# Moving the first shift, the first normalising and the second statistics within an FFN block

## The chip, the cores and the metric

The kernel runs on one core of one Trainium2 chip. The metric is the device time of one execution in microseconds (us), of which several runs are taken and the median is compared.

## The reference

One transformer layer with adaptive layer norm on 16 batches of 256 tokens, 128 features each. First attention (16 heads), then the feed-forward part (FFN) that this case is about:

```python
h = _layernorm(x, axis=-1) * (1 + cb) + sb          # modulated per batch
x = x + gb * ffn(h)
# ffn(h):
xn = layernorm(h) * ln_g + ln_b
abel = gelu(xn @ aw1 + ab1) @ aw2 + ab2              # dense path, 128 -> 512 -> 128
nonabel = rotate(moe(xn))                            # 6 experts 128 -> 256 -> 128, top 2, weighted
gate = sigmoid(concat(abel, nonabel) @ gc_w + gc_b)
return h + abel * (1 - gate) + nonabel * gate
```

## The kernel before, in words

The attention stage comes first (up to about 307 us), then the FFN stage, which works on 8 blocks (`BLOCKS`) of 4 tiles of 128 tokens. The rotation is folded into the experts' second weights beforehand. A block has 16 chunks (`CHUNKS`) of 128 hidden features: chunks 0 to 3 are the dense path, each pair after them is one expert. For each chunk TensorE does the first layer (L1060, three matmuls of 512 columns, into one of two PSUM banks), ScalarE the Gelu (L722) into one of four buffers `hid`, and TensorE, one chunk later, the second layer (L1034, eight instructions in the trace for four matmuls).

Each engine runs its own program, written out by hand: a function `ffn(q, f, p)` is called for each block by `blocks` (L313), q the block's number, f a number that says which cases hold (0 for the first, 1 and 2 in a loop for the middle ones, 7 for the last, 8 for the finish), p the buffer. Inside it a loop over the chunks c issues the work of this block, and the work for the next block (q + 1) and the end of the one before (q - 1) is placed at fixed chunks, which the table `CHUNK` (L73) gives. The engines are bound only by semaphores, and each engine executes in its order: an instruction that waits holds all that is behind it.

The steps for the next block q + 1, in the order in which they need each other:

- `stats_x` (VectorE, chunk 0): mean and variance of the residual tiles, L1210 and L1215 through `four_stats`.
- `rstd_of(0)` (GpSimd): L462 and L464, the reciprocal root `rs`. GpSimd then goes on to `diff` (L570, L572) of the block before.
- `shift(0)` (VectorE, chunk 2): L1222, `nb`, minus mean times `rs`, 128x4 elements.
- `hat_x` (ScalarE, chunks 3 and 4, two tiles each): L630, the normalised tiles in `h2`.
- `front` (GpSimd): L478 and L480, the modulation with scale and shift from `mod_b`, over 128x512 elements. The rows of `mod_b` are fetched by SP (L405), the shifts one step ahead.
- `stats_h` (VectorE, chunk 6), the same statistics of `h2`; `rstd_of(1)` (GpSimd), L462 and L464 again; behind that GpSimd has L582, L586 and L588, the base of the output of block q.
- `shift(1)` (VectorE, chunk 8), L1222 again; `hat_h` (ScalarE, chunks 8 and 9), L630 again.
- the turn to columns (TensorE, chunk 10, L834), `xn_evac` (ScalarE, L623), `split_xn` (VectorE, L1235 and L1237), the logits (TensorE, L840), the ranking of the experts and their weights (VectorE, L1250 to L1285), the gates' turn (TensorE, chunk 15, L1040).

What ends the block before, q - 1: in chunk 1 VectorE adds its last expert (`add_expert`, L1363, which reads PSUM), then forms the gate logit of the expert path (`gate_logit(1)`, L1378, four pieces) and `zsum` (L1390). In chunk 2 it also evacuates the bias product (L1373). ScalarE takes the tanh in chunk 4 (L727). VectorE mixes in chunk 4: `gmix` (L1418) and four L1423, which write `y_out`; SP stores it (L423). For block q itself VectorE evacuates the dense path in chunk 5 (L1429), adds expert e in chunk 7 + 2e (L1363), and forms the dense logit in chunk 10 (L1378).

The change touches the table `CHUNK` (L73) and the `ffn` functions of ScalarE (L716) and VectorE (L1381).

Of the kernel before, what the change touches and what calls it, by code (L numbers as in the profile page):

```python
# [55 lines left out]
BLOCKS = TILES // BT  # L56
# [16 lines left out]
CHUNK = dict(  # L73

    xn_turn=10, logits=11, gates_turn=15, biases=1,

    mix_tanh=4, x_hat=3, h_hat=8, xn_evac=10, gate_tanh=13,

    x_stats=0, weigh0=1, x_shift=2, mix=4, gates_evac0=3, dense_logit=10, h_stats=6, biases_evac0=7, h_shift=8,
    xn_split=11, rank=12, weigh=13, gates_evac=15, biases_evac=2,  # L80
)

# [19 lines left out]
def build(nc, a, out):  # L102
    with ExitStack() as ctx:
# [489 lines left out]
        def _(act):  # L593
# [40 lines left out]
            def hat_x(q1, r, halves):  # L634
                act_hat(0, q1, halves, lambda t: x_keep[:, bass.ds(BT * q1 + t, 1), :].rearrange("p o e -> p (o e)"), lambda t: h2[:, r, t, :], x_hat_ok)
# [79 lines left out]

            def ffn(q, f, p):  # L716
                front = 0 <= f + 1 < BLOCKS
                for c in range(CHUNKS):
                    if 0 <= f < BLOCKS:
                        need(act, layer2_done, CHUNKS * q + c - 3)  # L720
                        act.wait_ge(layer1_done, CHUNKS * q + c + 1)
                        act.activation(hid[:, c % 4, :], smax_bank[c % 2][:], ACT.Gelu, bias=b1c[:, c:c + 1]).then_inc(gelu_ok, 1)  # L722
                    if f == 0 and c == 0:
                        gate_tanh(0)
                    if c == CHUNK["mix_tanh"] and 0 <= f - 1 < BLOCKS:
                        act.wait_ge(mix_logit_ok, q)
                        act.activation(gth[:], zsum[:], ACT.Tanh, scale=0.5, bias=gcb_half[:]).then_inc(mix_tanh_ok, 1)  # L727
                    if c in (CHUNK["x_hat"], CHUNK["x_hat"] + 1) and front:
                        need(act, base_ok, q)
                        hat_x(q + 1, 1 - p, (c - CHUNK["x_hat"],))  # L730
                    if c in (CHUNK["h_hat"], CHUNK["h_hat"] + 1) and front:
                        act.wait_ge(h2_ok, q + 2)
                        act.wait_ge(xn_turned, q + 1)
                        hat_h(q + 1, 1 - p, (c - CHUNK["h_hat"],))
                    if c == CHUNK["xn_evac"] and front:
                        xn_evac(q + 1, mx)
                    if c == CHUNK["gate_tanh"] and front:
                        gate_tanh(q + 1)
                    if f == 0:

                        if c == 0:
                            o_evac(BATCH - 1, 1)
                        if c == 3:
                            o_turn(BATCH - 1)
# [365 lines left out]
        def _(dve):  # L1110
# [107 lines left out]
            def shift(k, q1):  # L1218

                dve.wait_ge(ffn_rstd_ok, 2 * q1 + k + 1)  # L1220
                need(dve, (x_hat_ok, xn_ok)[k], q1)
                dve.scalar_tensor_tensor(out=nb2[:, k], in0=mv2[:, k, :, 0], scalar=-1.0, in1=rs2[:, k],  # L1222
                                         op0=ALU.mult, op1=ALU.mult).then_inc(shift_ok, 1)
# [157 lines left out]
            def ffn(q, f, p):  # L1381
                for c in range(CHUNKS):
                    if c == 1 and 0 <= f - 1 < BLOCKS:
                        add_expert(q - 1, 1 - p, EXPERTS - 1)

                        dve.wait_ge(acc_ok, EXPERTS * q)
                        gate_logit(1, acc[:, 1 - p]).then_inc(mix_steps, 1)
                        dve.wait_ge(mix_steps, 2 * q - 1)
                        dve.wait_ge(dense_logit_ok, q)
                        dve.tensor_tensor(zsum[:], zpart[:, 0], zpart[:, 1], ALU.add).then_inc(mix_logit_ok, 1)  # L1390
                    if f == 0:
                        if c in (0, 1):
                            for k in (2 * c, 2 * c + 1):
                                dve.wait_ge(ew2_rot_done, k + 1)
                                if k < 3:
                                    dve.tensor_copy(ew2_rot[:, 4 * k:4 * k + 4, :], st_bank[k % 2][:].rearrange("p (c j) -> p c j", c=4)).then_inc(ew2_rot_ok, 1)
                                else:
                                    dve.wait_ge(diag_steps, 8)
                                    dve.tensor_tensor(eb2_rot[:], st_bank[1][:, 0:EMB].rearrange("p (o e) -> p o e", o=1).to_broadcast([P, BT, EMB]),
                                                      diag[:], ALU.mult).then_inc(eb2_steps, 1)  # L1400
                                    dve.wait_ge(eb2_steps, 1)
                                    dve.tensor_copy(eb2_parts[:], eb2_rot[:]).then_inc(eb2_steps, 1)
                                    dve.wait_ge(eb2_steps, 2)
                                    dve.tensor_tensor(eb2_parts[64:P], eb2_rot[64:P], eb2_parts[64:P].bitcast(F32), ALU.subtract).then_inc(ew2_rot_ok, 1)
                            if c == 0:
                                normalise(BATCH - 1, 1, mx)
                        if c == 6:
                            add_attention(BATCH - 1)
                    if f == 0:
                        if c == CHUNK["weigh0"]:  # L1410
                            weigh_experts(0, 0)
                        if c == CHUNK["gates_evac0"]:
                            take_gates(0)
                        if c == CHUNK["biases_evac0"]:
                            take_biases(0, 0)
                    if c == CHUNK["mix"] and 0 <= f - 1 < BLOCKS:
                        dve.wait_ge(mix_tanh_ok, q)
                        dve.tensor_scalar(gmix[:], gth[:], 0.5, 0.5, ALU.mult, ALU.add).then_inc(mix_steps, 1)  # L1418
                        dve.wait_ge(mix_steps, 2 * q)
                        dve.wait_ge(diff_ok, q)  # L1420
                        dve.wait_ge(base_ok, q)
                        for t in range(BT):
                            last = dve.scalar_tensor_tensor(out=y_out[:, 1 - p, t, :], in0=diff[:, t, :], scalar=gmix[:, t:t + 1],  # L1423
                                                            in1=y_out[:, 1 - p, t, :], op0=ALU.mult, op1=ALU.add)
                        last.then_inc(y_fin, 1)
                    if 0 <= f < BLOCKS:
                        if c == 5:
                            dve.wait_ge(layer2_done, CHUNKS * q + ACH)
                            dve.tensor_tensor(abel[:, p], pv_bank[0][:].rearrange("p (t e) -> p t e", t=BT),  # L1429
                                              ab2b.rearrange("p (o e) -> p o e", o=1).to_broadcast([P, BT, EMB]), ALU.add).then_inc(abel_ok, 1)  # L1430
                        if c >= 7 and c % 2 == 1:
                            add_expert(q, p, (c - 7) // 2)
                        if c == CHUNK["dense_logit"]:
                            dve.wait_ge(abel_ok, q + 1)
                            gate_logit(0, abel[:, p]).then_inc(dense_logit_ok, 1)
                    if 0 <= f + 1 < BLOCKS:
                        if c == CHUNK["x_stats"]:
                            stats_x(q + 1)
                        if c == CHUNK["x_shift"]:
                            shift(0, q + 1)  # L1440
                        if c == CHUNK["h_stats"]:
                            stats_h(q + 1, 1 - p)
                        if c == CHUNK["h_shift"]:
                            shift(1, q + 1)
                        if c == CHUNK["xn_split"]:
                            split_xn(q + 1, 1 - p)
                        if c == CHUNK["rank"]:
                            rank_experts(q + 1, my)
                        if c == CHUNK["weigh"]:
                            weigh_experts(q + 1, 1 - p)  # L1450
                        if c == CHUNK["gates_evac"]:
                            take_gates(q + 1)
                    if 0 < f < BLOCKS and c == CHUNK["biases_evac"]:
                        take_biases(q, p)
# [42 lines left out]
```

## Time and profile before

| | |
|---|---|
| median of 3 runs | 540.59 us (540.43 to 540.59) |
| profiled execution, own time | 544.38 us |
| its span, first to last instruction | 542.7 us |
| TensorE busy (matmuls) | 504.0 us, 93% |
| VectorE busy | 433.4 us, 80% |
| ScalarE busy | 313.6 us, 58% |
| GpSimd busy | 217.7 us, 40% |
| mean granted TensorE clock | 0.965 |

All times in the rows are of this profiled execution, counted from its first instruction. In the rows PE is TensorE, PEld its weight loads, DVE VectorE, ACT ScalarE, POOL GpSimd. A tile's name is the program's where there is one; buffers that share storage carry the name of the storage: `prob` also stands for `hid`, `abel` and `y_out`, `rot` for `diff`, `v_blocks` for `xn_tok`, `xn_t` and `acc`, `smax`, `st`, `pv`, `mx` and `my` are PSUM banks. A number in brackets at the end of a row is the time for which the engine stood idle ahead of it, and what released it.

### The profile page before, as it was taken

What the parts mean: (1) busy time and instruction counts of PE and PEld (TensorE: products, weight loads), DVE (VectorE), ACT (ScalarE), POOL (GpSimd) and SP (SyncE); (2) the same over time, 40 slices, a digit from 0 to 9 for tenths busy, and PEclk for the clock granted to TensorE, in tenths of its full rate; (3) what the DMA queues carried; (4) which work ended last, traced back from release to release, by engine and by line L of the source; (5) the groups of instructions that cost most, each with busy time, mean ns of one, the idle gap of its engine ahead of it and who ended that gap; (6) DMA issues with size and microseconds to landing.
All of it is one profiled execution on the core that took longest, in us unless ns stands there. A gap on an engine that the chain in (4) does not pass through costs nothing.

```text
span 542.7 us, 13749 instructions
## 1 busy us (share of the span) xinstructions
PE 504.0 (93%) x4259; PEld 396.5 (73%) x4259; DVE 433.4 (80%) x1203; ACT 313.6 (58%) x647; POOL 217.7 (40%) x335
## 2 busy tenths in 40 slices
PE   2489999999999999999999999999999999999993
PEld 1357766676666676666666789989898989898992
DVE  7755888888888888888897369798989888888754
ACT  1121567778877778777875545555555555555441
POOL 7751254443344433334243042525343433435222
PEclk9866999999999999999997999999999999999997
DMA  7730333322233333333202000101101020101000
GB/s 223 252 92 2 89 81 72 92 70 73 72 88 89 89 89 86 83 88 72 59 14 62 0 1 1 40 10 26 26 16 32 0 48 0 48 0 29 1 21 19
DMA packets 33654, 30.66 MB, mean 56 GB/s; under 512 B 3223, under 2 KB 32452, under 8 KB 33492
## 3 DMA queue, kind: packets, MB, share of 16 engines
q1 hardware_dynamic: 33620, 30.23, 20.5%
q8 instruction: 18, 0.29, 0.2%
q14 instruction: 16, 0.13, 0.1%
HBM read 10.78 MB, written 2.14 MB: 24 GB/s over the span
## 4 chain that ended last, share of the span: by engine, by line
PE 75%; DVE 11%; POOL 5%; issue 3%; ACT 3%; DMA 1%; SPq 0%; DVEq 0%; ACTq 0%; POOLq 0%
PE smax L868 16%; PE pv L778 11%; PE st L1034 11%; PE smax L1060 10%; PE mx L917 3%; PE pv L1034 3%; PE pv L828 3%; PE pv L817 2%; PE my L925 2%; PE st L874 2%; DVE row_max L1294 2%; POOL h L478 2%; DVE st L1210 1%; DVE nb L1222 1%; POOL h L480 1%
## 5 line engine op out<-in xcount | busy, mean ns | idle before, releaser
L1294 DVE TENSOR_REDUCE row_max<-smax 128x2 f32<-128x512 f32 x256 | 165.3, 684 | 30.4 <-PE smax L868 29.9
L652 ACT ACTIVATE prob<-st 128x512 f32<-128x512 f32 x256 | 140.2, 589 | 54.8 <-PE st L874 54.1
L722 ACT ACTIVATE prob<-smax,vec_cols 128x512 f32<-128x512 f32 x128 | 87.7, 685 | 93.7 <-PE smax L1060 93.2
L1060 PE MATMUL smax<-stacks 128*128 128x512 f32 x384 | 119.7, 420 | 0.0
L1034 PEld LDWEIGHTS st<-ew_rot,prob 128*128 128x128 f32 x768 | 99.8, 191 | 15.6 <-ACT prob L722 7.8
L868 PE MATMUL smax<-stacks 60*128 60x256 f32 x512 | 104.9, 318 | 2.8 <-DVE row_max L1294 2.1
L1034 PE MATMUL st<-ew_rot,prob 128*128 128x128 f32 x768 | 101.8, 275 | 4.8 <-ACT prob L722 4.8
L868 PEld LDWEIGHTS smax<-stacks 60*128 60x128 f32 x512 | 73.3, 190 | 44.0 <-DVE row_max L1294 21.8
L874 PE MATMUL st<-stacks 62*128 62x256 f32 x512 | 102.8, 314 | 0.8 <-ACT prob L652 0.8
L874 PEld LDWEIGHTS st<-stacks 62*128 62x128 f32 x512 | 71.4, 186 | 2.8 <-ACT prob L652 1.2
L778 PE MATMUL pv<-prob,v_blocks 128*32 128x256 f32 x1024 | 69.2, 388 | 0.0
L1060 PEld LDWEIGHTS smax<-stacks 128*128 128x128 f32 x384 | 63.5, 190 | 6.0
L1363 DVE SCALAR_TENSOR_TENSOR v_blocks<-st,w_gate,v_blocks 128x128 f32<-128x128 f32 x192 | 53.9, 341 | 11.9 <-PE st L1034 11.4
L778 PEld LDWEIGHTS pv<-prob,v_blocks 128*32 128x32 f32 x1024 | 26.9, 110 | 20.2 <-issue 0.8
L462 POOL TENSOR_SCALAR ve<-mv 128x4 f32<-128x4 f32 x16 | 3.7, 229 | 85.9 <-DVE mv L1215 85.9
L547 POOL TENSOR_TENSOR wo_gated<-w_attn,gate_b 128x128 f32<-128x128 f32 x16 | 7.3, 457 | 73.0 <-PE mx L800 57.6
L1034 PEld LDWEIGHTS pv<-w_ffn,prob 128*128 128x128 f32 x256 | 33.5, 191 | 2.7
L1034 PE MATMUL pv<-w_ffn,prob 128*128 128x128 f32 x256 | 33.7, 274 | 0.0
L495 POOL TENSOR_SCALAR var_eps<-mv 128x2 f32<-128x2 f32 x17 | 3.7, 220 | 63.6 <-DVE mv L1313 63.5
L917 PE MATMUL mx<-h_t,w_attn 128*128 128x256 f32 x64 | 20.8, 454 | 1.3 <-ACT h_t L657 1.3
L657 ACT ACTIVATE h_t<-mx,mod_t 128x256 f32<-128x256 f32 x16 | 9.0, 564 | 22.2 <-PE mx L907 22.2
L570 POOL TENSOR_TENSOR rot<-v_blocks,prob 128x512 f32<-128x512 f32 x8 | 11.0, 1370 | 25.4 <-DVE v_blocks L1363 25.4
(215 smaller groups left out, 795.2 us busy)
## 6 DMA issues: line engine op xcount, KB each, us to landing
stacks<-qk_parts SPq DMA_DIRECT2D x128, 128.0 KB, 2.5
w_ffn<-in_w_ffn SPq DMA_DIRECT2D x1, 2051.0 KB, 16.7
gate_b<-mod_dram SPq DMA_DIRECT2D x16, 128.0 KB, 2.9
mod_b<-mod_dram SPq DMA_DIRECT2D x16, 128.0 KB, 2.9
out<-prob SPq DMA_DIRECT2D x8, 256.0 KB, 2.3
stacks<-max_rows SPq DMA_DIRECT2D x64, 8.0 KB
mod_b<-mod_dram SPq DMA_DIRECT2D x16, 64.0 KB, 3.2
w_attn<-in_w_attn SPq DMA_DIRECT2D x1, 768.0 KB, 4.9
```

Source lines behind the costliest of these rows:

```text
L570: pool.tensor_tensor(diff[:], acc[:, 1 - p], abel[:, 1 - p], ALU.subtract).then_inc(diff1, 1)
L652: act.activation(prob[:, n % 8, :], st_bank[n % 2][:], ACT.Exp, scale=SCALE).then_inc(exp_done, 1)
L722: act.activation(hid[:, c % 4, :], smax_bank[c % 2][:], ACT.Gelu, bias=b1c[:, c:c + 1]).then_inc(gelu_ok, 1)
L778: last = pe.matmul(pv_bank[r][VW * j:VW * (j + 1), 0:SEQ], v_blocks[:, u, t, 8 * r + 2 * j + i, :], prob[:, (4 * g + j) % 8, SEQ * t:SEQ * ...
L828: last = pe.matmul(pv_bank[1][:, P * g:P * (g + 1)], gen_t[:, g, :], (rot if k else ident4)[:, g, :], start=True, stop=True)
L868: return pe.matmul(smax_bank[n % 2][:, SEQ * t:SEQ * (t + 1)], q_stack[row:row + TERMS, un, m, P * t:P * (t + 1)], k_stack[row:row + TERMS ...
L874: return pe.matmul(st_bank[n % 2][:, SEQ * t:SEQ * (t + 1)], k_stack[row:row + TERMS + 2, u, m, P * t:P * (t + 1)], q_stack[row:row + TERM ...
L917: last = pe.matmul(mx[:, SEQ * i:SEQ * (i + 1)], w, h_t[:], start=True, stop=True)
L1034: last = pe.matmul(bank[:, EMB * t:EMB * (t + 1)], hid[:, c % 4, P * t:P * (t + 1)], w, start=first and t == 0, stop=final, skip_group_che ...
L1060: last = pe.matmul(smax_bank[c % 2][:], w1_parts[:, wi, P * c:P * (c + 1)], xn_parts[:, p, xi, :], start=i == 0, stop=i == 2)
L1294: dve.tensor_reduce(row_max[:, (u + 1) % 2, place(n, u + 1)[2], :], smax_bank[n % 2][:].rearrange("p (t k) -> p t k", t=TPB), AX_X, ALU.ma ...
L1363: last = dve.scalar_tensor_tensor(out=acc[:, p, t, :], in0=st_bank[e % 2][:, EMB * t:EMB * (t + 1)], scalar=w_gate[:, p, t, e:e + 1], in1= ...
```

## The change

For the middle blocks (f from 1 to 6) `shift(0)` is issued in chunk 1, ahead of the gate logit of the block before, and no longer in chunk 2; `hat_x` is in chunks 2 and 3 instead of 3 and 4; `stats_h` is in chunk 4, behind the mixing, instead of chunk 6; `shift(1)` is in chunk 7, behind expert 0, instead of chunk 8. In the first block (f = 0) all stay where they were. No operation is added or removed.

```diff
-    mix_tanh=4, x_hat=3, h_hat=8, xn_evac=10, gate_tanh=13,
+    mix_tanh=4, x_hat=2, h_hat=8, xn_evac=10, gate_tanh=13,
-    x_stats=0, weigh0=1, x_shift=2, mix=4, gates_evac0=3, dense_logit=10, h_stats=6, biases_evac0=7, h_shift=8,
+    x_stats=0, weigh0=1, x_shift=2, mix=4, gates_evac0=3, dense_logit=10, h_stats=4, biases_evac0=7, h_shift=7,
...
             def ffn(q, f, p):
                 front = 0 <= f + 1 < BLOCKS
+                x_hat = CHUNK["x_hat"] + (f == 0)
                 for c in range(CHUNKS):
...
-                    if c in (CHUNK["x_hat"], CHUNK["x_hat"] + 1) and front:
+                    if c in (x_hat, x_hat + 1) and front:
                         need(act, base_ok, q)
-                        hat_x(q + 1, 1 - p, (c - CHUNK["x_hat"],))
+                        hat_x(q + 1, 1 - p, (c - x_hat,))
...
                     if c == 1 and 0 <= f - 1 < BLOCKS:
                         add_expert(q - 1, 1 - p, EXPERTS - 1)
+                        if f < BLOCKS - 1:
+                            shift(0, q + 1)
 
                         dve.wait_ge(acc_ok, EXPERTS * q)
                         gate_logit(1, acc[:, 1 - p]).then_inc(mix_steps, 1)
...
-                        if c == CHUNK["x_shift"]:
+                        if f == 0 and c == CHUNK["x_shift"]:
                             shift(0, q + 1)
-                        if c == CHUNK["h_stats"]:
+                        if c == CHUNK["h_stats"] + 2 * (f == 0):
                             stats_h(q + 1, 1 - p)
-                        if c == CHUNK["h_shift"]:
+                        if c == CHUNK["h_shift"] + (f == 0):
                             shift(1, q + 1)
```

## Rows read from the trace of the kernel before

**Rows 1.** The page's part 1, busy time of each engine.
```profile
PE 504.0 (93%) x4259; PEld 396.5 (73%) x4259; DVE 433.4 (80%) x1203; ACT 313.6 (58%) x647; POOL 217.7 (40%) x335
```
**Rows 2.** Busy time by stretches: middle block, us, engines, clock, DMA share, GB/s.
```profile
395.19:423.34 28.15, 27.32 (x192) 24.86 (x191) 24.55 (x91) 14.83 (x27) 11.70 (x11) 1.00 0.09 23
```
**Rows 3.** Waits over five middle blocks: total us, times, longest.
```profile
PE st L1034 <- ACT prob L722: 4.0, 5, 0.8
```
**Rows 4.** Time line of ScalarE, middle block: start, duration, instruction.
```profile
398.60 0.69 ACT L722 ACTIVATE prob<-smax,vec_cols 128x512 f32<-128x512 f32 x1 [1.14 <-PE smax L1060]
...
401.04 0.88 ACT L630 ACTIVATE h<-x_keep,nb,rs 128x128 f32 x2 [0.17 <-DVE nb L1222]
...
402.40 0.29 ACT L727 ACTIVATE gth<-zsum,gcb_half 128x4 f32<-128x4 f32 x1
...
408.12 0.69 ACT L722 ACTIVATE prob<-smax,vec_cols 128x512 f32<-128x512 f32 x1 [0.90 <-PE smax L1060]
410.58 0.88 ACT L630 ACTIVATE v_blocks<-h,nb,rs 128x128 f32<-128x128 f32 x2 [1.77 <-DVE nb L1222]
411.36 0.67 ACT L722 ACTIVATE prob<-smax,vec_cols 128x512 f32<-128x512 f32 x1
```
**Rows 5.** Time line of TensorE and its weight loads, middle block.
```profile
401.34 1.09 PEld L1034 LDWEIGHTS pv<-w_ffn,prob 128*128 128x128 f32 x8
...
412.08 0.97 PEld L1034 LDWEIGHTS st<-ew_rot,prob 128*128 128x128 f32 x8 [1.26 <-ACT prob L722]
412.08 1.16 PE L1034 MATMUL st<-ew_rot,prob 128*128 128x128 f32 x8 [0.82 <-ACT prob L722]
```
**Rows 6.** Time line of VectorE, middle block.
```profile
396.45 1.13 DVE L1363 SCALAR_TENSOR_TENSOR v_blocks<-st,w_gate,v_blocks 128x128 f32<-128x128 f32 x4
...
399.65 1.19 DVE L1390 TENSOR_TENSOR zsum<-zpart 128x4 f32<-128x4 f32 x1
400.76 0.15 DVE L1222 SCALAR_TENSOR_TENSOR nb<-mv,rs 128x4 f32<-128x4 f32 x1
...
402.92 2.17 DVE L1423 SCALAR_TENSOR_TENSOR prob<-rot,gmix,prob 128x128 f32<-128x128 f32 x4
405.01 0.68 DVE L1429 TENSOR_TENSOR prob<-pv,bcast 128x512 f32<-128x512 f32 x1
406.34 0.87 DVE L1210 BATCH_NORM_STATS2 st<-h 128x6 f32<-128x128 f32 x4 [0.65 <-POOL h L480]
407.36 0.38 DVE L1215 BATCH_NORM_AGGREGATE mv<-st 128x2 f32<-128x6 f32 x4 [0.15 <-DVE st L1210]
...
409.31 1.23 DVE L1222 SCALAR_TENSOR_TENSOR nb<-mv,rs 128x4 f32<-128x4 f32 x1 [0.54 <-POOL rs L464]
410.46 1.11 DVE L1363 SCALAR_TENSOR_TENSOR v_blocks<-st,w_gate,v_blocks 128x128 f32<-128x128 f32 x4
```
**Rows 7.** Time line of GpSimd, middle block.
```profile
397.03 1.04 POOL L464 TENSOR_TENSOR rs<-ve,nh 128x4 f32<-128x4 f32 x1
398.04 1.41 POOL L570 TENSOR_TENSOR rot<-v_blocks,prob 128x512 f32<-128x512 f32 x1
399.53 1.28 POOL L572 TENSOR_TENSOR rot<-rot,mod_b 128x512 f32<-128x512 f32 x1
403.53 1.41 POOL L478 TENSOR_TENSOR h<-h,mod_b 128x512 f32<-128x512 f32 x1 [2.71 <-ACT h L630]
...
409.25 1.27 POOL L582 TENSOR_TENSOR prob<-prob,h 128x512 f32<-128x512 f32 x1
```
**Rows 8.** The instructions of L1195: ns, minimum, median and maximum, first and last start.
```profile
L1195 DVE TENSOR_SCALAR todo<-gscale,due_below x16: 219/221/4415, 74.3 to 285.4; 128x4 f32<-128x4 f32 x16
```
**Rows 9.** Time line of GpSimd around that last L1195 (285.44).
```profile
285.29 4.53 POOL L541 TENSOR_TENSOR stacks<-w_ffn,stacks 128x2048 fp32r<-128x2048 f32 x1
```
**Rows 10.** Chain that ended last, middle block: start, us that the piece adds.
```profile
414.37 0.89 PE st L1034 x8
```
**Rows 11.** Time line of GpSimd, block 2.
```profile
368.46 1.04 POOL L464 TENSOR_TENSOR rs<-ve,nh 128x4 f32<-128x4 f32 x1
```

## The prediction

> **What bounds the kernel now.** I read the busy shares of the page first. Over the whole span TensorE is busy for 93%, VectorE for 80%, ScalarE for 58% and GpSimd for 40% [rows 1]. An average over stages doesn't say what an edit in one stage is worth, so the second view is the table by stretches, with one stretch for a whole FFN block. A middle block (395.19 to 423.34) takes 28.15 us, of which TensorE's matmuls fill 27.32 at granted clock 1.00 [rows 2]. The stage is bound by TensorE, and what can be won is what it stands idle, some 0.8 us a block. The third view, the waits over five such blocks, names what it waits for: matmul L1034 waits for the Gelu L722, 5 times, 4.0 us in total, 0.8 at the longest [rows 3]. Nothing else stops TensorE there.
>
> The fourth view is the time line of the middle block, engine by engine. The Gelu of chunk 8 starts at 408.12. ScalarE's next work is `hat_h` (L630), which waits 1.77 for `nb` (L1222) and starts at 410.58; the Gelu of chunk 9 is queued behind it and starts at 411.36 [rows 4], where the rhythm of 1.59 would have put it at 409.71. TensorE needs it for the second layer of chunk 9: the weight load of L1034 starts at 412.08 after 1.26 idle, the matmul after 0.82 idle [rows 5]. A Gelu that is late by 1.65 costs the load 1.26, so about 0.4 of lateness is free.
>
> Why `nb` is late is the point of the trace. It is released by GpSimd's `rs`, is issued at 409.31 and takes 1.23, until 410.54, though the same instruction takes 0.15 at 400.76 [rows 6]. GpSimd's next instruction, L582, started at 409.25 and ends at 410.52 [rows 7]. A VectorE instruction on operands in SBUF, issued just after a GpSimd tensor-tensor started, stands still until that one ends. `zsum` does the same (399.65, 1.19) under L572, and a tensor-scalar (L1195) that takes 0.221 took 4.415 once [rows 8], under GpSimd's L541 of 4.53 [rows 9]. VectorE instructions that read PSUM are not held: four of L1363 take 1.11 beside L582 and its successor [rows 6].
>
> What a block loses: the 0.82 of idle time and the filling of the pipeline behind it. The eight matmuls after the wait take 1.16 [rows 5], where the chain of waits has 0.89 for eight such in the rhythm [rows 10]: 0.27. **That is 1.09 a block.** The edit holds for blocks 1 to 6, so at most 6 x 1.09 = 6.5 us can be won.
>
> **The change part by part,** in the times of the middle block.
>
> *First shift.* The first statistics stay where they are, and GpSimd's L464 for them still ends at 398.07. VectorE is free of the last expert at 397.58, so `shift(0)` in front of the gate logit waits 0.5 for it and is issued at about 398.10. GpSimd's `diff` (L570) starts at 398.04 [rows 7], the order of issue of 409.25 and 409.31 again, so I price `nb` as held until L570 ends: at 1.28 unhindered that is 399.32, `nb` at 399.34, against 400.91 now, 1.57 sooner. The four logit pieces go behind it: the first fits into the gap of 0.08 between L570 and L572, L572 (from 399.40, 1.42) holds the second until 400.97, and the last two and `zsum` end near 401.55 instead of 400.84. The reader of `zsum` is the tanh at 402.40 [rows 4]: 0.85 of cover, so this costs nothing; with the cover gone each us would be one of the Gelus behind the tanh. The bias evacuation L1373 moves to 401.5 to 402.2, still ahead of `gmix`.
>
> *First normalising.* The first half follows the Gelu of chunk 2 (398.60) and starts at 399.34 + 0.13 = 399.47 (0.13 from 400.91 to 401.04). The Gelu of chunk 3 comes 0.79 after it, at 400.26 instead of 400.18; its reader's load starts at 401.34 [rows 5], so that lies in the free 0.4. The second half runs from 400.83 to 401.70, and the front L478 starts at 401.78 instead of 403.53; GpSimd is idle from 400.82. No DMA is moved: SP sent the shifts of `mod_b` in the step before, and the store waits for the mixing as it did.
>
> *The mixing* now lies under L478 and L480. L478 runs 401.78 to 403.06. `gmix`, issued at 402.71, is a tensor-scalar, and by [rows 8] it is held, to about 403.08. The first L1423 (403.12) and L480 (403.14) then race. If GpSimd is first, L480 ends at 404.42 and the four L1423 at 405.37; if VectorE is first, L480 ends at 404.56 and the four at about 405.25. Now they end at 405.09 [rows 6]. Their readers, the store and the next block's `diff`, are far off.
>
> That race is where the Trainium skill can be weighed. SBUF — State Buffer, section Who interferes with whom, says that of a VectorE instruction with two SBUF inputs and a GpSimd one that reads SBUF, the first to issue takes the shared pair whole and the other blocks. [Rows 6 and 7] agree, 1.23 against 0.15 for `nb`. By it alone the mixing wins its gap and the statistics start 0.1 earlier, 0.5 us less in the sum.
>
> *Second statistics and shift.* `stats_h` behind the mixing starts at 405.3 instead of 406.34, 1.04 sooner, takes its 1.40 and ends at 406.70; GpSimd's L462 and L464 for it, 1.55 as now, end at 408.25, and L582 starts at 408.21. The dense evacuation L1429 slips behind it, from 405.69 to 407.3; L582 reads it 0.9 later, so it is covered. Expert 0 then runs 407.3 to 408.4. `shift(1)`, in chunk 7 but behind expert 0, is issued at 408.35, after L582 began, and is held to 409.51. `hat_h` starts at 409.55, the Gelu of chunk 9 at 410.33, and its reader's load at 411.05 where it wanted 410.82. **The 1.26 of idle time shrinks to 0.23**, which I count as 0.15 of the block (between nothing and 0.25). In four of the six blocks L464 for x ends 0.4 sooner in the block (block 2: 369.50, with its first Gelu at 367.05) [rows 11], which takes 0.05 of that away: 0.10.
>
> The sum: 6.5 - 2 x 0.15 - 4 x 0.10 = 5.8 us. The profiled execution took 544.38 with a span of 542.7, the median is 540.59; the wait is the same in each block, so I take the difference off the median: **534.8 us**. Bounds: 6.5 if nothing is left, with 0.3 of spread 533.8; 4.8 if 0.25 and the hand-overs that I took as 0.04 to 0.13 are each a little longer.
>
> **The rivals.** (a) *The second wait remains in part.* Behind the race everything hangs in a row: mixing, statistics, `rs`, L582. If L478 starts late, or the mixing is held a third time, `nb` gains 0.5 instead of 1.03: 3 us saved, 537.6, with 2 to 4.8 about it. For it: two holds follow each other within 2 us there. Against: each hold seen ends with one GpSimd instruction.
>
> (b) *Slower: the first shift loses both gaps.* If `nb(0)` is held by L570 and again by L572, it ends at 400.74. ScalarE then stands in chunk 2, the Gelu of chunk 3 starts at 401.66 and ends at 402.33, and TensorE's load waits 1.04 at 401.34; in the blocks with the earlier L464, 0.6. The front starts near 403.2, the mixing loses both its gaps, and about 0.56 is left at chunk 9. That is 1.6 in two blocks and 1.18 in four against 1.09 now: 2 x 0.5 + 4 x 0.1 = 1.4 slower, 542.0. It is decided by whether `nb` is through at 399.7, where the free 0.4 is used up. Against it: nothing held in [rows 6] waits for a second GpSimd instruction.
>
> (c) *No change: VectorE sets the block.* It is busy for 24.55 of 28.15 [rows 2]. If its chain from the split to the gates doesn't come forward, TensorE waits at the gates' turn (L1040) for what it won, 540.6. Against it: expert 1, the dense logit and expert 2 start behind `nb` and come forward with it.
>
> **How the numbers follow.** The forecast has 0.62, (a) 0.20, (b) 0.10, (c) 0.08. Faster by over 0.2% (1.1 us, about what a measurement of this kernel can tell from no change) takes the forecast, (a) and a little of (c): 0.83; same 0.08; slower 0.09. The range goes from 533.8 to the weak end of (a), 2 us saved, 538.6, and leaves out (b) and (c), 0.18.
>
> **What would show it.** Right: `nb(0)` held once, for about 1.25, and ending 4.1 after the block's first Gelu; L478 at 6.6 after it; `nb(1)` ending at 14.3 instead of 15.35; TensorE's waits for L722 near 0.1 a block; blocks of 27.2 us. Wrong: a wait of TensorE in chunk 3, `nb(0)` of over 2 us, `nb(1)` still ending near 15, or a wait of TensorE for VectorE.

## The result, and the profile after

Measured against 16 runs of the kernel before, the three of the table above among them, the changed kernel takes 0.9926 of its time (95% interval 0.9901 to 0.9952). On the 540.59 us of before that is 4.0 us less, between 2.6 and 5.4, or 536.6 us; the forecast was 5.8 less, 534.8. The medians of all 16 runs of each are 546.32 and 538.45, which is 7.9 apart. The ratio leaves out, for each kernel by itself, the runs more than 1.5% above its fastest, and that is not even-handed here: it drops the 546.30 and 546.34 of the kernel before and keeps the six runs of the changed kernel from 538.16 to 539.86, which with 6.4 us added (what the trace shows below) are their like, so a part of the distance from 4.0 to 6.4 can come from this alone. The profiled execution has a span of 530.9 us where the one before had 542.7, and an own time of 532.6 against 544.38. So three numbers stand side by side, 4.0, 5.8 and 11.8, and the trace tells what each of them holds.

First the stage that was changed. Busy time by stretches, from the first Gelu of block 1 to that of block 7: length of the stretch, then matmuls, weight loads, VectorE, ScalarE, GpSimd, granted clock, DMA share, GB/s. The kernel before:

```profile
338.89:507.77 168.88, 164.10 (x1143) 149.26 (x1142) 144.64 (x527) 89.22 (x163) 70.57 (x66) 1.00 0.09 22
```

The same six blocks, and the middle block (block 3), in the changed kernel:

```profile
333.45:495.96 162.51, 162.51 (x1143) 149.38 (x1142) 145.85 (x527) 89.61 (x162) 68.82 (x66) 1.00 0.09 23
387.59:414.69 27.10, 27.10 (x192) 24.86 (x191) 24.78 (x91) 14.93 (x27) 11.47 (x11) 1.00 0.10 24
```

The blocks are 168.88 - 162.51 = 6.37 us shorter, 1.06 each, and TensorE's matmuls fill them from end to end, where 27.32 of 28.15 was filled [rows 2]. The waits over the six blocks of the changed kernel (total us, times, longest) have no wait of a matmul left, where there were 0.8 us a block [rows 3]:

```profile
POOL h L478 <- ACT h L630: 7.8, 6, 1.5
...
ACT v_blocks L630 <- DVE nb L1223: 4.0, 6, 0.7
...
PEld st L1035 <- ACT prob L723: 0.5, 3, 0.2
```

Now the middle block's time line. Its first Gelu is at 387.59 here and at 395.19 before, so 7.60 is to be added for a comparison with [rows 4 to 7]. ScalarE:

```profile
391.00 0.69 ACT L723 ACTIVATE prob<-smax,vec_cols 128x512 f32<-128x512 f32 x1 [1.14 <-PE smax L1061]
391.88 0.88 ACT L630 ACTIVATE h<-x_keep,nb,rs 128x128 f32 x2 [0.19 <-DVE nb L1223]
392.67 0.67 ACT L723 ACTIVATE prob<-smax,vec_cols 128x512 f32<-128x512 f32 x1
...
394.76 0.29 ACT L728 ACTIVATE gth<-zsum,gcb_half 128x4 f32<-128x4 f32 x1
...
400.52 0.69 ACT L723 ACTIVATE prob<-smax,vec_cols 128x512 f32<-128x512 f32 x1 [0.90 <-PE smax L1061]
401.92 0.88 ACT L630 ACTIVATE v_blocks<-h,nb,rs 128x128 f32<-128x128 f32 x2 [0.71 <-DVE nb L1223]
402.70 0.67 ACT L723 ACTIVATE prob<-smax,vec_cols 128x512 f32<-128x512 f32 x1
```

`hat_h` waits 0.71 where it waited 1.77 [rows 4], and the Gelu of chunk 9 starts 15.11 us after the block's first instead of 16.17. VectorE:

```profile
390.51 1.24 DVE L1223 SCALAR_TENSOR_TENSOR nb<-mv,rs 128x4 f32<-128x4 f32 x1 [0.53 <-POOL rs L464]
...
393.70 0.16 DVE L1393 TENSOR_TENSOR zsum<-zpart 128x4 f32<-128x4 f32 x1
...
395.07 0.41 DVE L1421 TENSOR_SCALAR gmix<-gth 128x4 f32<-128x4 f32 x1 [0.61 <-ACT gth L728]
395.52 2.23 DVE L1426 SCALAR_TENSOR_TENSOR prob<-rot,gmix,prob 128x128 f32<-128x128 f32 x4
397.68 0.86 DVE L1211 BATCH_NORM_STATS2 st<-h 128x6 f32<-128x128 f32 x4
398.69 0.38 DVE L1216 BATCH_NORM_AGGREGATE mv<-st 128x2 f32<-128x6 f32 x4 [0.15 <-DVE st L1211]
...
400.64 1.24 DVE L1223 SCALAR_TENSOR_TENSOR nb<-mv,rs 128x4 f32<-128x4 f32 x1
```

GpSimd:

```profile
390.45 1.28 POOL L570 TENSOR_TENSOR rot<-v_blocks,prob 128x512 f32<-128x512 f32 x1
391.81 1.28 POOL L572 TENSOR_TENSOR rot<-rot,mod_b 128x512 f32<-128x512 f32 x1
394.18 1.28 POOL L478 TENSOR_TENSOR h<-h,mod_b 128x512 f32<-128x512 f32 x1 [1.09 <-ACT h L630]
395.54 1.28 POOL L480 TENSOR_TENSOR h<-h,mod_b 128x512 f32<-128x512 f32 x1
...
400.58 1.28 POOL L582 TENSOR_TENSOR prob<-prob,h 128x512 f32<-128x512 f32 x1
```

Both `nb` are held now: the first under L570 (390.51 to 391.75, L570 ends at 391.73), the second under L582 as before, but 1.06 sooner in the block (400.64 + 1.24 - 387.59 = 14.29 against 15.35). `gmix` takes 0.41 instead of 0.17, and the mixing is held under L480. TensorE at chunk 9, weight load and matmul:

```profile
403.42 0.97 PEld L1035 LDWEIGHTS st<-ew_rot,prob 128*128 128x128 f32 x8 [0.20 <-ACT prob L723]
...
403.50 1.08 PE L1035 MATMUL st<-ew_rot,prob 128*128 128x128 f32 x8
```

The load is 0.20 late instead of 1.26 [rows 5], and the matmul behind it isn't late at all.

**What else is in the 11.8.** Of the 11.8 us between the two spans 6.4 lie in the blocks. The other 5.4 lie ahead of the first Gelu of block 0, at 307.12 before and at 301.67 after, where no instruction was changed. The clock column points to the cause. The kernel before, from 20 to 60 us and from 280 to 310:

```profile
20.00:60.00 40.00, 32.91 (x139) 24.32 (x140) 24.19 (x64) 9.21 (x22) 15.83 (x26) 0.70 0.31 83
...
280.00:310.00 30.00, 28.61 (x236) 20.73 (x235) 16.64 (x37) 18.59 (x40) 8.27 (x8) 0.89 0.10 29
```

The changed kernel:

```profile
20.00:60.00 40.00, 32.47 (x168) 24.05 (x168) 27.59 (x72) 11.91 (x28) 17.92 (x30) 0.87 0.31 85
...
280.00:310.00 30.00, 28.16 (x227) 21.02 (x225) 17.88 (x48) 16.04 (x31) 8.19 (x9) 0.94 0.10 28
```

The same changed kernel, profiled once more (experiment `again`):

```profile
20.00:60.00 40.00, 32.99 (x136) 24.41 (x138) 24.19 (x64) 9.22 (x22) 15.83 (x26) 0.66 0.31 82
...
280.00:310.00 30.00, 28.62 (x225) 19.93 (x224) 15.83 (x36) 18.40 (x39) 8.68 (x8) 0.83 0.11 29
```

Two executions of one kernel have a granted clock of 0.87 and 0.66 in the first stretch and of 0.94 and 0.83 in the second; their first Gelu is at 301.67 and 309.01, their spans are 530.9 and 538.2, and the difference of 7.3 us is all there. One profile warns against reading the clock column alone. It is that of `nb1_first`, an experiment below, whose first Gelu is at 307.74:

```profile
20.00:60.00 40.00, 33.15 (x136) 24.42 (x136) 23.87 (x63) 9.24 (x22) 15.87 (x26) 1.00 0.30 81
```

TensorE got through the same 136 matmul instructions as in `again`, at a stated clock of 1.00 instead of 0.66. The two profiles of the changed kernel are apart as their clocks are, but this one is late with no low clock recorded in that stretch, so the clock as the cause of the spread is likely, and not shown for every execution. The times of all runs spread likewise, from 537.2 to 556.5 for the kernel before and from 532.6 to 549.4 for the changed one, which is more than the effect.

### The profile page after: what moved, and what is told of

The parts are those of the page before. It is cut to its first block, busy times and chain, and to the rows that moved or that the text cites. A ratio compares the mean times of both kernels' runs of the same rounds, so it can differ in the third digit from the quotient of the medians.

```text
span 530.9 us, 13749 instructions
## 1 busy us (share of the span) xinstructions
PE 496.5 (94%) x4259; PEld 392.1 (74%) x4259; DVE 433.2 (82%) x1203; ACT 314.1 (59%) x647; POOL 216.3 (41%) x335
## 4 chain that ended last, share of the span: by engine, by line
PE 89%; DVE 7%; DMA 1%; issue 1%; ACT 1%; POOL 0%; SPq 0%; DVEq 0%; POOLq 0%; ACTq 0%
PE smax L1061 17%; PE st L1035 16%; PE smax L869 16%; PE pv L779 11%; PE pv L1035 5%; PE mx L918 3%; PE pv L818 3%; PE pv L829 2%; PE my L926 2%; PE st L875 2%; DVE row_max L1295 2%; PE mx L801 1%; PE pv L812 1%; DMA w_attn<-in_w_attn 1%; PE my L787 1%
## 5 line engine op out<-in xcount | busy, mean ns | idle before, releaser
L1035 PEld LDWEIGHTS st<-ew_rot,prob 128*128 128x128 f32 x768 | 99.9, 191 | 9.1 <-ACT prob L723 1.0
L869 PE MATMUL smax<-stacks 60*128 60x256 f32 x512 | 103.5, 314 | 2.8 <-DVE row_max L1295 2.1
L869 PEld LDWEIGHTS smax<-stacks 60*128 60x128 f32 x512 | 72.0, 187 | 43.1 <-DVE row_max L1295 21.3
L1035 PE MATMUL st<-ew_rot,prob 128*128 128x128 f32 x768 | 101.2, 275 | 0.0
L1364 DVE SCALAR_TENSOR_TENSOR v_blocks<-st,w_gate,v_blocks 128x128 f32<-128x128 f32 x192 | 53.8, 341 | 11.8 <-PE st L1035 11.4
L1035 PEld LDWEIGHTS pv<-w_ffn,prob 128*128 128x128 f32 x256 | 33.5, 191 | 2.7
L1035 PE MATMUL pv<-w_ffn,prob 128*128 128x128 f32 x256 | 33.7, 274 | 0.0
L570 POOL TENSOR_TENSOR rot<-v_blocks,prob 128x512 f32<-128x512 f32 x8 | 10.5, 1308 | 25.4 <-DVE v_blocks L1364 25.4
```

Source lines behind the costliest of these rows:

```text
L869: return pe.matmul(smax_bank[n % 2][:, SEQ * t:SEQ * (t + 1)], q_stack[row:row + TERMS, un, m, P * t:P * (t + 1)], k_stack[row:row + TERMS ...
L1035: last = pe.matmul(bank[:, EMB * t:EMB * (t + 1)], hid[:, c % 4, P * t:P * (t + 1)], w, start=first and t == 0, stop=final, skip_group_che ...
L1364: last = dve.scalar_tensor_tensor(out=acc[:, p, t, :], in0=st_bank[e % 2][:, EMB * t:EMB * (t + 1)], scalar=w_gate[:, p, t, e:e + 1], in1= ...
```

## The experiments

In what follows "the six blocks" is the time from the first Gelu of block 1 to that of block 7 in the profile, 168.88 before and 162.51 after. It was the same to within 0.02 us in the three profiles of the changed kernel. The timed ratios are given with it. `again`, `first_only`, `second_only` and `hat_only` are timed against the same runs of the kernel before, and so are `again2` and the three experiments with added waits.

**The changed kernel again,** twice.

> The changed kernel once more, to settle the size. If the gain is only what TensorE no longer waits in blocks 1 to 6, the six blocks are 6.4 us shorter in the profile (27.1 instead of 28.15 each) and the timed ratio is 0.988. If the busier TensorE gets a lower granted clock in return, the blocks in the profile keep 27.1 us but the ratio stays near 0.993 and the changed kernel's runs show a lower mean clock than the profile's 0.983.

> The changed kernel a third time, beside the three of this call: ratio 0.988 if only the wait counts, 0.993 if the clock takes a part back.

Timed: 0.995 (0.9895 to 1.0004) and 0.9882 (0.9759 to 1.0006). The six blocks of the first:

```profile
340.80:503.32 162.52, 162.52 (x1143) 149.38 (x1142) 145.87 (x527) 89.57 (x162) 68.82 (x66) 1.00 0.09 23
```

The six blocks are the same again, at clock 1.00 throughout, so the shorter blocks don't cost any clock in the blocks themselves. A gain of 6.4 on 540.6 us would be a ratio of 0.9882. The interval of the second repeat holds it, that of the first repeat (from 0.9895) and that of the first result (from 0.9901) don't. The medians of all runs, on the other hand, differ by 7.9, 5.6 and 11.4 us in the three comparisons. So the timing alone doesn't tell how much of the 6.4 arrives in the whole kernel. The traces say more: in all eleven profiles of this case what lies behind the first Gelu of block 7 takes 34.86 to 34.94 us, and block 0 takes 31.76 to 31.79 in nine and 32.8 in two. Beside the six blocks it is the time up to the first Gelu of block 1 that differs. Whether the clock in the attention stage has anything to do with the FFN's order wasn't tried; no instruction of that stage is changed.

**The first part alone:** shift ahead of the gate logit and `hat_x` in chunks 2 and 3; statistics and second shift as before.

```diff
-    x_stats=0, weigh0=1, x_shift=2, mix=4, gates_evac0=3, dense_logit=10, h_stats=4, biases_evac0=7, h_shift=7,
+    x_stats=0, weigh0=1, x_shift=2, mix=4, gates_evac0=3, dense_logit=10, h_stats=6, biases_evac0=7, h_shift=8,
...
-                        if c == CHUNK["h_stats"] + 2 * (f == 0):
+                        if c == CHUNK["h_stats"]:
...
-                        if c == CHUNK["h_shift"] + (f == 0):
+                        if c == CHUNK["h_shift"]:
```

> Shift in front of the gate logit and first normalising a chunk sooner, second statistics and shift left where they were. By the chain that I worked out (mixing held until 405.4, dense evacuation in front of the statistics) the statistics start at 406.0 instead of 406.34, nb of h comes 0.3 us sooner, each block is 0.3 us shorter: 1.9 us, ratio 0.9965. If the two parts are worth the same and simply add, it is 3.2 us, ratio 0.994.

Its six runs, from 538.38 to 553.50, are too few for a ratio (the medians are 550.14 and 546.13). The six blocks, and `hat_h` in block 3 (first Gelu at 399.92):

```profile
344.65:510.63 165.98, 164.13 (x1143) 149.27 (x1142) 146.27 (x527) 89.55 (x162) 68.81 (x66) 1.00 0.09 23
```

```profile
414.85 0.88 ACT L630 ACTIVATE v_blocks<-h,nb,rs 128x128 f32<-128x128 f32 x2 [1.31 <-DVE nb L1223]
```

2.9 us shorter, 0.48 a block, where the chain said 0.3 and the simple sum 0.5. The number alone is nearer to the sum, but the time line speaks for the chain: the front is as early as in the full change (L478 6.58 after the first Gelu), and the statistics start at 10.67 instead of 10.09, because they stand behind the dense evacuation. I had put them at 10.8. The second `nb` ends at 14.89 instead of 15.35, and these 0.46 are what the block gains.

**The second part alone:** `stats_h` in chunk 4 and the shift in chunk 7, for blocks 1 to 6.

```diff
-    x_stats=0, weigh0=1, x_shift=2, mix=4, gates_evac0=3, dense_logit=10, h_stats=6, biases_evac0=7, h_shift=8,
+    x_stats=0, weigh0=1, x_shift=2, mix=4, gates_evac0=3, dense_logit=10, h_stats=4, biases_evac0=7, h_shift=7,
...
-                        if c == CHUNK["h_stats"]:
+                        if c == CHUNK["h_stats"] + 2 * (f == 0):
...
-                        if c == CHUNK["h_shift"]:
+                        if c == CHUNK["h_shift"] + (f == 0):
```

> Second statistics behind the mixing and second shift in chunk 7 alone. The statistics wait for the front, which ends at 406.30 as before, so they start at 406.34 and nb of h comes at 410.54 as before; VectorE waits 1.2 us more in front of the dense evacuation and expert 0 ends near 409.5, where TensorE wants its bank at 409.28: no gain, 0 to 0.25 us a block lost, ratio 1.000 to 1.003. If the parts simply add, 3.2 us faster, ratio 0.994.

Timed 0.9976 (0.9925 to 1.0027). The six blocks, and the statistics in block 3 (first Gelu at 390.90):

```profile
334.65:503.59 168.94, 164.10 (x1143) 148.99 (x1142) 144.29 (x527) 89.34 (x162) 70.56 (x66) 1.00 0.08 22
```

```profile
402.07 0.87 DVE L1210 BATCH_NORM_STATS2 st<-h 128x6 f32<-128x128 f32 x4 [1.25 <-POOL h L480]
```

Nothing gained: 0.06 us more. VectorE waits 1.25 for the front where it waited 0.65 [rows 6], and starts the statistics at the same place, 11.17. The parts give 2.9 and 0 alone and 6.4 together, so they don't add: the second one removes a queue, which pays only once what it waits for is early.

**The normalising alone,** a chunk sooner (`x_hat = 2 + (f == 0)`) with the shift left in chunk 2.

```diff
-    mix_tanh=4, x_hat=3, h_hat=8, xn_evac=10, gate_tanh=13,
+    mix_tanh=4, x_hat=2, h_hat=8, xn_evac=10, gate_tanh=13,
...
+                x_hat = CHUNK["x_hat"] + (f == 0)
...
-                    if c in (CHUNK["x_hat"], CHUNK["x_hat"] + 1) and front:
+                    if c in (x_hat, x_hat + 1) and front:
...
-                        hat_x(q + 1, 1 - p, (c - CHUNK["x_hat"],))
+                        hat_x(q + 1, 1 - p, (c - x_hat,))
```

> First normalising a chunk sooner with the shift left in chunk 2. ScalarE stands in chunk 2 until nb at 400.91, the Gelu of chunk 3 starts at 401.83 instead of 400.18, and with 0.4 us of lateness free TensorE waits about 1.1 us more in each of six blocks (2.2 us instead of 1.1 in all): 6 us slower, ratio 1.011. If ScalarE's order costs nothing as long as its sum of work is small (it is busy for 53% of the block), no change.

Timed 1.0141 (1.0076 to 1.0206), slower. The six blocks, the waits of TensorE in them, and `hat_x` in block 3 (first Gelu at 405.17):

```profile
347.20:521.61 174.41, 165.74 (x1143) 148.79 (x1142) 147.04 (x527) 88.88 (x162) 69.77 (x66) 1.00 0.09 21
```

```profile
PE st L1035 <- ACT prob L723: 5.1, 6, 0.9
PE pv L1035 <- ACT prob L723: 3.6, 6, 0.8
```

```profile
411.03 0.88 ACT L630 ACTIVATE h<-x_keep,nb,rs 128x128 f32 x2 [1.76 <-DVE nb L1223]
```

5.5 us longer. There are two waits a block now, the old one at chunk 9 (`st`) and a new one at chunk 3 (`pv`, the dense path's bank), and the old one isn't a bit smaller. The earlier shift is what makes the earlier normalising possible.

**The hold taken away in the kernel before:** GpSimd starts L582 only after `nb` of h. Nothing is moved.

```diff
+                    if 0 < f < BLOCKS - 1:
+                        pool.wait_ge(shift_ok, 2 * q + 4)
                     pool.wait_ge(abel_ok, q + 1)
```

> The kernel before, with one wait added: in blocks 1 to 6 GpSimd starts L582 only when nb of h is done. If GpSimd's running tensor-tensor is what holds nb, nb takes 0.15 instead of 1.23 and ends near 409.47 instead of 410.54, the Gelu of chunk 9 comes at 410.3 and the blocks are about 1.0 us shorter, 6 us in all, ratio 0.989: as much as the whole change. If nb is slow for a reason of its own (its semaphore, its operands), nothing changes.

Timed 0.9876 (0.9772 to 0.9979). The six blocks, and in block 3 (first Gelu at 393.62) `nb` on VectorE and GpSimd's base, which is L584 in this kernel:

```profile
339.50:501.98 162.48, 162.48 (x1143) 149.27 (x1142) 138.69 (x527) 89.22 (x162) 70.90 (x66) 1.00 0.09 23
```

```profile
407.76 0.16 DVE L1224 SCALAR_TENSOR_TENSOR nb<-mv,rs 128x4 f32<-128x4 f32 x1 [0.54 <-POOL rs L464]
```

```profile
408.19 1.28 POOL L584 TENSOR_TENSOR prob<-prob,h 128x512 f32<-128x512 f32 x1 [0.46 <-DVE nb L1224]
```

The same instruction, at the same place, released by the same `rs`: 0.16 instead of 1.23. GpSimd's running tensor-tensor was the whole of it, and one wait of GpSimd, which cost it 0.46 of idle time, is worth what the change is worth: 6.4 us.

**The same wait in the changed kernel,** and then also one ahead of L570 for the first shift (`pool.wait_ge(shift_ok, 2 * q + 3)`).

> The changed kernel with the same wait: nb of h ends 1.1 us sooner still (12.0 us after the first Gelu instead of 13.9 to 14.3). If TensorE is now the bound, nothing is left to win and the blocks stay at 27.1 us, within 0.3 us of the changed kernel in all. If a part of the wait in chunk 9 still stood, up to 0.1 us a block more.

> The changed kernel with GpSimd waiting for both shifts before L570 and L582: the first nb takes 0.15 and ends 1.1 us sooner too, which wants the first half of the normalising no sooner than the Gelu of chunk 2 allows, so blocks of 27.1 us again. If the hold of the first shift costs TensorE anything, the blocks with the loop's branch (3 and 5) lose the 0.03 to 0.08 us by which the Gelu of chunk 3 is late.

Timed 0.9879 (0.9762 to 0.9996) and 0.9841 (0.9769 to 0.9913). The six blocks of the one and of the other:

```profile
339.27:501.73 162.46, 162.46 (x1143) 149.73 (x1142) 143.43 (x527) 90.71 (x162) 69.77 (x66) 1.00 0.09 23
```

```profile
350.76:513.22 162.46, 162.46 (x1143) 149.74 (x1142) 143.00 (x527) 90.82 (x163) 71.10 (x66) 1.00 0.09 23
```

162.46 both times, 0.05 below the change. With `nb` free by another 1.1 us nothing more comes: the blocks are at what TensorE's own work takes. None of these versions is faster than the change by an amount that can be told.

**The slower rival's place:** the changed kernel with the first shift held back until L572 is done.

```diff
                         if f < BLOCKS - 1:
+                            dve.wait_ge(diff_ok, q)
                             shift(0, q + 1)
```

> The changed kernel with the first shift held back until L572 is done, the place of the slower rival. nb of x should end 5.2 us after the block's first Gelu (5.6 in blocks 3 and 5) instead of 3.7 and 4.2. By the 0.4 us of free lateness in chunk 3, the Gelu of chunk 3 is late by 0.9 and 1.3 and TensorE loses 0.5 and 0.9 there. The rival added another 0.56 at chunk 9, which makes blocks of 28.2 and 28.6. By the profile of the changed kernel, in which the mixing lost both gaps and chunk 9 still lost nothing, I now expect less there, since chunk 9 moves back with TensorE: blocks of 27.6 to 27.9 and 28.0 to 28.2, so faster than the kernel before in the first case (168.9 us for the six blocks becomes 166 to 168) and slower in the second (170).

Timed 1.0082 (1.0039 to 1.0124), slower. The six blocks, and in block 3 (first Gelu at 391.38) the first shift and both normalisings:

```profile
334.79:505.14 170.35, 165.64 (x1143) 148.75 (x1142) 134.79 (x527) 88.85 (x162) 68.83 (x66) 1.00 0.09 22
```

```profile
396.90 0.16 DVE L1223 SCALAR_TENSOR_TENSOR nb<-mv,rs 128x4 f32<-128x4 f32 x1 [3.14 <-POOL rot L572]
```

```profile
397.20 0.88 ACT L630 ACTIVATE h<-x_keep,nb,rs 128x128 f32 x2 [1.73 <-DVE nb L1223]
...
407.25 0.88 ACT L630 ACTIVATE v_blocks<-h,nb,rs 128x128 f32<-128x128 f32 x2 [1.20 <-DVE nb L1223]
```

170.35 is 1.5 us more than before. The prediction had priced this rival at 1.4 more; what I wrote later, ahead of this run, was that it might well be faster than before, with blocks of 27.6 to 27.9, and that fell: the blocks took 28.20 and more. `hat_h` still waits 1.20 here, against 0.71 in the changed kernel, so the rest at chunk 9 doesn't move back with TensorE: the mixing and the front are late by more than TensorE is (the second `nb` ends 15.83 after the block's first Gelu instead of 14.29, the Gelu of chunk 8 starts at 13.98 instead of 12.93).

## Why the prediction was right or wrong

*What bounds the stage, and what can be won:* the sum is right, its parts are not. I put the loss at 1.09 a block, 0.82 of idle time and 0.27 of filling; a middle block without any wait, as in `after_both_first`, is 28.15 - 27.07 = 1.08 shorter. But the 0.27 set 1.16, a duration from the time line, against 0.89, what the chain view adds for a piece. By the time line alone eight in the rhythm take 1.05. TensorE before the wait, in the kernel before:

```profile
409.50 1.05 PE L1034 MATMUL st<-ew_rot,prob 128*128 128x128 f32 x8
410.31 0.94 PE L1060 MATMUL smax<-stacks 128*128 128x512 f32 x3
```

In the rhythm of 1.59 the next L1034 would have started at 411.09, and it started at 412.08: 0.99 late. The idle column has 0.82 since it counts from the end of L1060. What follows it starts 1.00 later (413.08), where in the changed kernel it is 0.92 (403.50 to 404.42): 0.08. So 0.99 and 0.08, and that 0.82 and 0.27 came to nearly the same is luck.

*The hold of VectorE by GpSimd:* right where it sets the block, and shown by the one-wait experiment. The first `nb` was held once, for 1.24, and ended 4.16 after the block's first Gelu (4.1 was written); `zsum` ended at 6.27 (6.36), ahead of the tanh; the statistics started at 10.09 (10.11); the second `nb` ended at 14.29 (14.3). The rule as I wrote it, any VectorE instruction on operands in SBUF under any GpSimd tensor-tensor, is too wide. L464 is a tensor-tensor too (397.03 to 398.07, [rows 7]), and in the kernel before the first logit piece took its usual time under it, while the fourth was held under L570:

```profile
397.61 0.29 DVE L1378 CUSTOM_DVE_ANT_0 gen_t<-v_blocks,bcast 128x128 f32<-128x128 f32 x1
...
398.25 1.35 DVE L1378 CUSTOM_DVE_ANT_0 gen_t<-v_blocks,bcast 128x128 f32<-128x128 f32 x1
```

What is shown are holds by the 128x512 instructions and by L541; under the 128x4 one there was none. Why is open.

*The race of the mixing with L480:* I gave both outcomes. `gmix` was held to 395.48, the first L1426 is stamped 395.52 and L480 395.54, and GpSimd won: L480 took its bare 1.28 and the four L1426 took 2.23. The rule of the Trainium skill (SBUF — State Buffer, section Who interferes with whom), that the first to issue takes the pair, would by these stamps have given it to VectorE. The lock agrees with both `nb` here and not with the logit piece that ran under L464; who is first is not to be read from stamps that differ by 0.02.

*What is left at chunk 9:* mis-sized. I turned 0.23 us of lateness of the weight load into 0.15 and 0.10 us of the block, 0.7 in the sum. The load was late by 0.20, and its matmuls took 1.08 instead of 1.05: 0.03 and no idle time. Hence 6.4 instead of 5.8 in the stage.

*From the stage to the time of the kernel:* **this is the step that failed.** I took the difference off the median of three runs, 540.59, with 0.3 us of spread, since they lay within 0.16 us. Over 16 runs the median of the kernel before is 546.32, its runs spread over 19 us and those of the changed kernel over 17, in the profiles all of it ahead of block 1. I had put nothing in the sum for that, and took 1.1 us for what a measurement can tell, where the intervals of the three comparisons are 2.8, 5.9 and 13 us wide. So the timed gain of 4.0 (2.6 to 5.4) came out below the forecast of 5.8 while the stage gained 6.37, more than forecast. That 536.6 lies inside my range of 533.8 to 538.6 says little for it: the range came from the rivals and not from how one execution differs from the next. How much of the 2.4 between 4.0 and 6.4 is the choice of runs, how much chance, and whether the changed FFN has any effect on the time ahead of it, stays open.

*The rivals:* (a) didn't occur, and the first part alone shows its size, 2.9 us saved when `nb` of h gains 0.46. (b) didn't occur since `nb` got through at the first gap; forced, it costs what was said. (c) didn't occur: VectorE is busy for 24.78 of 27.10 and TensorE never waits for it in the six blocks.

## What to carry to other kernels

An engine's small instruction that takes 1.2 us in one place and 0.15 in another was held here, and did no more work: look at what GpSimd started just ahead of it, and try first whether that one can start a little later. One wait there did what four moves did.

Moves along one chain don't add: the worth of a second move shows only with the first, and the normalising moved without its shift made the six blocks 5.5 us longer. Price a change in the stage where it acts, and before writing down a range for the whole, ask how much two executions of the same kernel differ outside that stage.

## What the runs showed of the hardware that I had not expected

The granted clock differs from execution to execution of one kernel with nothing changed. In all profiles taken here but that of `nb1_first` TensorE is recorded at the 1.2 GHz level for a part of the first 40 to 68 us; in all of them it is so again for a stretch that starts between 285.5 and 296.5 us, 14 to 23 us ahead of the first Gelu. In the kernel before that starts at 289.8, and TensorE had been busy for 5.18 of 6.00 us ahead of it (from 284 to 290). How long the second stretch lasted ranged from 3.4 to 24 us. In `again2` it reached into the FFN's block 0, which took 32.83 us instead of 31.78. It never touched blocks 1 to 6, whose clock is 1.00 in every row above.

A weight load that started 0.20 us late cost its matmuls 0.03 (1.08 instead of 1.05). That fits the lead which the load has over the matmul in the rhythm, 0.23 (ahead of the wait, the load of L1035 starts at 401.68 and its matmul at 401.91):

```profile
401.68 1.09 PEld L1035 LDWEIGHTS st<-ew_rot,prob 128*128 128x128 f32 x8
...
401.91 1.05 PE L1035 MATMUL st<-ew_rot,prob 128*128 128x128 f32 x8
```
